# Layer 1's score pass on stretches of eight groups, and a ring of one-hots one group shorter in all three score passes

**Trace summary.** The page is one execution under the profiler, slowest core; times in us unless marked ns, Lnnn a source line. Parts: engine busy times, 40 slices in busy tenths (PEclk is TensorE's granted clock), DMA queues, the critical chain, the costliest instruction groups (busy, mean ns, idle before and its releaser), DMA issues. The chain is left out here.

```text
span 13186.7 us, 166398 instructions
## 1 busy us (share of the span) xinstructions
PE 6864.3 (52%) x37699; PEld 5993.2 (45%) x37700; DVE 6678.6 (51%) x22176; ACT 1992.1 (15%) x5857; POOL 6970.5 (53%) x7263
## 2 busy tenths in 40 slices
PE   5555444445554555200194555656666566655545
PEld 4544333335554555200143455545655466654444
DVE  7444355555555555300164555656666444445555
ACT  0222100001110111000021111222222211111112
POOL 2555556646664666677404555335554455545554
PEclk9999955556666666555596777878887555557777
DMA  0000111111111111200043222111111211123322
GB/s 9 1 1 1 28 40 44 44 40 42 42 42 41 42 43 42 44 8 7 13 157 91 73 75 74 58 39 36 39 38 40 58 39 40 40 60 80 81 80 77
DMA packets 423918, 610.80 MB, mean 46 GB/s; under 512 B 170931, under 2 KB 300039, under 8 KB 423031
## 3 DMA queue, kind: packets, MB, share of 16 engines
q0 software_dynamic: 258560, 488.38, 14.5%
q1 hardware_dynamic: 164691, 114.44, 3.0%
q10 hardware_dynamic: 292, 3.41, 0.1%
HBM read 516.73 MB, written 89.02 MB: 46 GB/s over the span
## 5 line engine op out<-in xcount | busy, mean ns | idle before, releaser
L979 POOL DMA_INDIRECT hop_rows<-hops,src_gather x1568 | 1482.8, 946 | 1075.7 <-issue 438.9
L1022 PE MATMUL hop_sums<-hop_rows,hop_weighted 128*128 x4992 | 1144.6, 401 | 923.8 <-DVE k_x L1069 575.3
L1022 PEld LDWEIGHTS hop_sums<-hop_rows,hop_weighted 128*128 128x128 f32 x4992 | 996.9, 297 | 1013.3 <-issue 1011.8
L1309 POOL DMA_INDIRECT l_pass_rows<-related,k_dst_typed x832 | 789.5, 949 | 1173.1 <-POOLq L72 484.8
L1309 POOL DMA_INDIRECT l_pass_rows<-left_table,k_dst_other x832 | 797.4, 958 | 916.4 <-DVE l_pass_terms L1665 502.6
L1309 POOL DMA_INDIRECT l_pass_rows<-key_table,k_src_other x832 | 787.8, 947 | 724.9 <-DVE l_pass_scores L1606 344.0
L1788 POOL DMA_INDIRECT l_weigh_rows<-row_table,l_weigh_ring x832 | 807.7, 971 | 650.8 <-ACT l_weigh_ring L1752 406.3
L626 POOL DMA_INDIRECT src_sorted<-src_scatter_records,src_scatter_places x784 | 753.0, 960 | 590.3 <-DVE src_scatter_places L614 374.1
L1403 PE MATMUL l_pass_sums<-l_pass_zero 128*128 128x272 bf16 (+1 forms) x1210 | 261.1, 305 | 1421.0 <-DVE l_total L1497 1033.6
L979 POOL DMA_INDIRECT hop_rows<-in_x,src_gather x784 | 743.8, 949 | 477.6 <-issue 223.6
L1172 POOL DMA_INDIRECT dst_sorted<-rec,dst_places x784 | 803.5, 1025 | 309.2 <-issue 261.8
(11 more groups left out here) (452 smaller groups left out, 18827.2 us busy)
## 6 DMA issues: line engine op xcount, KB each, us to landing
related<-l_tables_rows SPq DMA_DIRECT2D x50, 1024.0 KB
hop_rows<-hops,src_gather POOLq DMA_INDIRECT x1568
l_pass_rows<-related,k_dst_typed POOLq DMA_INDIRECT x832
l_pass_rows<-left_table,k_dst_other POOLq DMA_INDIRECT x832
l_pass_rows<-key_table,k_src_other POOLq DMA_INDIRECT x832
l_weigh_rows<-row_table,l_weigh_ring POOLq DMA_INDIRECT x832
src_sorted<-src_scatter_records,src_scatter_places POOLq DMA_INDIRECT x784
hop_rows<-in_x,src_gather POOLq DMA_INDIRECT x784
```

Of the source, the lines that this page charges most:

```text
L979: nc.gpsimd.indirect_dma_start(rows[:, s * G + g, :], None, table_in, bass.IndirectOffsetOnAxis(ap=o.gather[:, c:c + 1], axis=0),).then_in ...
L1022: last = nc.tensor.matmul(sums[:, b, g, :], weighted[:, s % SLOTS, g, :], rows[:, bass.ds(slots[g], 1), :], start=True, stop=True)
L1309: nc.gpsimd.indirect_dma_start(rows[:, s, g, :], None, table, bass.IndirectOffsetOnAxis(ap=index[:, c:c + 1], axis=0),).then_inc(got[s], 16)
```

**Old kernel.**

| what | value |
|---|---|
| time, median of 3 runs | 13182.63 us |
| the profiled execution's own time | 13188.54 us |
| its span in the trace | 13186.7 us, 166398 instructions |
| PE busy | 6864.3 us (52%) |
| DVE busy | 6678.6 us (51%) |
| ACT busy | 1992.1 us (15%) |
| POOL busy | 6970.5 us (53%) |
| mean granted TensorE clock | 0.696 of full speed |
| DMA, software queue (gathers, scatters) | 258560 packets, 488.38 MB, 14.5% of 16 engines' span |

**Task.**

```python
# layer 1: e is a score per edge and head, softmax over the edges that share dst
e = (q[dst] * kt).sum(-1) * relation_pri[edge_type] * scale
m = jax.ops.segment_max(e, dst, num_segments=n)
ex = jnp.exp(e - m[dst])
denom = jax.ops.segment_sum(ex, dst, num_segments=n)
a = ex / denom[dst]
agg = jax.ops.segment_sum(a[..., None] * vt, dst, num_segments=n)
# layer 2: leaky_relu(x_l[src] + x_r[dst], 0.2) weighed by att, softmax over dst
# layer 3: q[src] . k[dst], softmax over src (segment_max over src), sum over dst
# layer 0: three hops of segment_sum(edge_weight * z[col], row)
```

**Change tried.** The score pass of layer 1 is called with `wg` = 8, so its `lag` is 14, and its ring of gathered rows, `lag + 1`, has 15 groups where it had 11. The ring of one-hots is `lag + 1` groups in all three passes, where it was `lag + 2`. `mark` for group n waits until ScalarE has widened group n - hots. The flags `begins` and the scratch tile `picked` are bf16, and the constants `before` and `ones` live only as long as the sort; `countb` is gone.

```diff
@@ make_constants
-            nc.vector.tensor_copy(k.countb[:], k.count[:])
@@ read_breaks
-    turned = ps("turned", [TQ, 2, 512])
+    turned = ps("turned", [TQ, 2, 512], BF16)
-            last = nc.tensor.transpose(turned[...], o.begins[...], k.ident[:])
+            last = nc.tensor.transpose(turned[...], o.begins[...], k.identb[:])
@@ softmax_pass
-    hots = lag + 2
+    hots = lag + 1
     ring = lag + 1 if values_at is not None else 4
-        picked = sb("picked", [P, 2, strips])
+        picked = sb("picked", [P, 2, strips], BF16)
@@ graph_network
-        k.before = sb("before", [P, P])
-        k.countb = sb("countb", [P, P], BF16)
-        k.ones = sb("ones", [P, P])
-            o.begins = sb(f"{n}_begins", [P, CH])
+            o.begins = sb(f"{n}_begins", [P, CH], BF16)
+            k.before = sort.enter_context(nc.sbuf_tensor("k_before", [P, P], F32))
+            k.ones = sort.enter_context(nc.sbuf_tensor("k_ones", [P, P], F32))
@@ layer 1's call of softmax_pass
-                         k.x, None, False, total, (k.x[:], x_home), None, 4, "l1_pass")
+                         k.x, None, False, total, (k.x[:], x_home), None, 8, "l1_pass")
```

More of the change, by code:

```diff
@@ L844, in _ @@
         for q in range(QT):
-            last = nc.tensor.transpose(turned[:, q // 4, q % 4 * P:(q % 4 + 1) * P], o.begins[:, q * TQ:(q + 1) * TQ], k.ident[:])
+            last = nc.tensor.transpose(turned[:, q // 4, q % 4 * P:(q % 4 + 1) * P], o.begins[:, q * TQ:(q + 1) * TQ], k.identb[:])
         last.then_inc(turned_ok, 1)
@@ L2913, in graph_network @@
         row_table = dram("row_table", [NPD, 2 * D + HEADS3])
-        make_constants(nc, k)
         with ExitStack() as sort:
+            k.before = sort.enter_context(nc.sbuf_tensor("k_before", [P, P], F32))
+            k.ones = sort.enter_context(nc.sbuf_tensor("k_ones", [P, P], F32))
+            make_constants(nc, k)
             by_dst.block_base = sort.enter_context(nc.sbuf_tensor("dst_block_base", [P, CH], F32))
```

**Estimate beforehand.** Three score passes were taken to be bounded by waits in hand-offs between VectorE, TensorE and ScalarE, no engine full. 13182.6 - 120 (longer stretch) + 150 (ring, layer 2) + 20 (ring, layers 1 and 3) gave about 13230 us, between 13030 and 13400.

**After the run.** The edit saved 0.73% of the run time.

| | before | after |
|---|---|---|
| time, median of 8 runs each | 13179.61 us (13169.89 to 13193.22) | 13084.1 us (13077.72 to 13092.87) |
| ratio, 95% interval | | 0.9927 (0.9916 to 0.9937) |
| gathers of layer 1's pass, first to last | 1476.8 us | 1380.4 us |
| gathers of layer 2's pass | 1533.7 us | 1496.1 us |
| gathers of layer 3's pass | 1377.4 us | 1409.8 us |

The kernel is 0.7% faster. The spans of the gathers (first to last start of a pass's `DMA_INDIRECT`, read at its line) sum up the change: -96.4, -37.6 and +32.4 us, together -101.6 us, beside -96.1 us for the whole profiled span. What stands before, between and behind the passes moved by a few us.

A forecast was written before the change was run, and what follows sets the result against it.

The forecast's parts named there:

- the longer stretch in layer 1: Layer 1's score pass: 26 stretches of eight groups instead of 52 of four, minus 120 us net.
- VectorE's work saved: Layer 1: each removed stretch saves VectorE 3.5 us of work, mostly a dozen small operations that don't grow with length.
- The scans: Layer 1: four VectorE scans per stretch, 0.48 us apiece, claimed to double with the stretch's length.
- The waits saved: Layer 1: each of 26 removed stretches saves 2 us of waiting.
- The deeper pipeline: End of layer 1's pass: four more slots of pipeline cost some 20 us.
- the price of the shorter ring: One-hot ring one group shorter in all three passes: plus 150 us likeliest in layer 2, 20 us for layers 1 and 3.
- Half of this hides in the stall behind it: Layer 2: VectorE's 6.95 us idle hides half the 4.5 us delay, leaving 2.2 us on every second group.
- The late mark: Layer 2: VectorE's mark waits for ScalarE's widening, which comes behind its Relu, and would be 4.5 us late.
- the forecast at full strength: Layer 2: 2.2 us charged to each of 104 groups, every second one, giving plus 230 us.
- The forecast's own rival: Ring's extra wait falls wholly into existing stalls, only the longer stretch's gain remains: 13060 us; chance of faster 0.36.
- The 0.36 given to a faster kernel: Whole kernel: chance of 0.36 that the change makes it faster by over 0.2%.
- The 16-bit begins, the scratch tile and the freed constants: The 16-bit begins, shorter constants and their freed memory lie off the path: zero.

**Why the prediction was wrong.**

The change did two things to the time: it made layer 1's stretches twice as long, and it made the ring of one-hots one group shorter in all three passes. The forecast was 13230 us, slower by 50 us; measured was 13084 us, faster by 96 us.

**The main cause is the longer stretch in layer 1.** The forecast for it was -120 us; the pass got 96.4 us shorter. With the old ring in layers 2 and 3 and the long stretch in layer 1 the kernel ran at 0.9888 of the time before, while with the 16-bit tiles and freed constants alone it stood at 0.9996 and with the shorter ring alone at 1.001. The mechanism was right; two of its three sizes were off. (1) VectorE's work saved was put at 3.5 us a stretch; the durations of the dropped operations do sum to about that (88 us over 26 stretches), but small operations overlap their neighbours, and VectorE's busy time fell by 42.7 us, 1.6 us each. The scans, which were to double with the length, went from 0.48 to 0.74 us, which saved a little more than forecast. (2) The waits saved were put at 2 us each; they were 53.7 us, 2.1 us each, as forecast. (3) The deeper pipeline was charged 20 us at the end of the pass; the time from the last gather of layer 1 to the first of layer 2 went from 180.1 to 181.3 us. The size also differs by chip: on one where the kernel before took 13439 us, the same stretch gave 148 us, and there the waits saved were 99 us, 3.8 us each; why is not known. The longer stretch also brings layer 1 a ring of gathered rows of 15 instead of 11 groups; with nearly all gathers left out, where that ring holds nothing up, layer 1's pass still got 109 us shorter.

**The step that failed is the price of the shorter ring.** With one group fewer in the ring, VectorE marks a group only once ScalarE has widened one more, and the forecast read a delay of 4.5 us from one place in layer 2. "Half of this hides in the stall behind it", it said, and charged 2.2 us to every second group, which made +150 us for layer 2 as the likeliest and +20 us for the two others. The late mark was seen rightly: VectorE does wait 381 us at the mark in layer 2 of the changed kernel. But its other waits fell by more (its idle time in the pass went from 604.3 to 565.6 us), and the pass got 37.6 us shorter. With the shorter ring as the only change the kernel took 13451.9 us beside 13439.0 us: layer 2 39 us shorter than with the old ring, layer 3 55 us longer, layer 1 unchanged. So the ring's price is 13 us in the whole (0 to about 25 us), not 170.

**Why the wait costs nothing in layer 2.** The stall behind the mark was taken for something that hides half of a delay. It is a hold that covers nearly all of it: in half of layer 2's hand-offs TensorE's signal came over 1 us late, mostly while GpSimd was 4 us or more into a burst of gathers, and it came free with a median of 1.7 us behind the burst's end. At the very place that the forecast read, the delayed mark could by that reading be made at 9315.3 us, while the scan behind it was held until 9318.40 us by the signal of a transpose that was over at 9314.07 us. With nearly all gathers left out no signal was late, the three passes ran at 5.12, 5.19 and 4.40 us a group instead of 7.1, 7.4 and 6.7 (part of that is GpSimd's own time for the gathers, 5.0 us a group), and there the shorter ring did cost layer 2 64 us. That is still 0.31 us a group; the forecast at full strength, 2.2 us on every second group, was 1.1. Reading one pair of marks in the timeline and multiplying it by 104 oversized it by more than three times.

**Why layer 2 became shorter and not only equal** can't come from an added wait with all durations fixed; a duration must have changed. Two things did. In the kernel with the shorter ring alone, GpSimd's gathers of layer 2 came in 42 bursts of four and 64 of eight where they came in 5 and 80 with the old ring (1300 us of the pass each), and a burst of four ends before most signals are late. The mean lateness of layer 2's transposes and own-row products went with it, from 1.7 to 1.1 us (1100 us of the pass each, signals without a record counted as on time); between the kernel before and the changed one it went from 1.8 to 1.1 us. The granted clock rose from 0.75 to 0.82, and TensorE's weight loads took 840 instead of 890 us. Which of the two carries the 39 us was not separated. In layer 3 bursts of four did not become more (11 with the old ring, 9 with the new), the mean lateness stayed (2.5 and 2.6 us), the granted clock too (0.52 and 0.51), and the pass became longer; that fits, but what sets layer 3's 55 us was not tested, and without the gathers its sign turned. It stays open.

**The forecast's own rival came closest.** It said that the ring's wait falls wholly into stalls that exist already and only the longer stretch remains, with 13060 us; measured was 13084 us. The 0.36 given to a faster kernel was too little, for the trace before had the sign of it: waits of up to 8.15 us with a DMA named as releaser, at places where the code waits for a transpose that had ended 7 us earlier by the record. The 6.95 us that the forecast used stood in such a row.

The 16-bit begins, the scratch tile and the freed constants were put at zero and measured at 0.9996 of the time before.

**What to carry to other kernels.**

When all engines of a pass stand half idle, don't simply add up a delay found between two engines in the timeline: ask first what the delayed engine waits for next, and whether that moves at all. A wait whose named releaser is not in the code's own waits can mark a late signal. Here such holds made the ring's new wait free, and it had a price of 64 us in layer 2 once they were gone. Count the price of small operations by the busy time of the engine (a union), not by the sum of their durations: here 1.6 us a stretch, not 3.5.

**What was not expected of the hardware.**

In this kernel TensorE's semaphore updates came up to some ten us (11.8 at most, for the transposes and own-row products) behind the work they report while GpSimd issued indirect gathers of 128 rows each, 1.25 us apart. In layer 1 of the kernel before, four signals of matmuls that were over at 7715.12, 7716.28, 7716.39 and 7716.62 us by the record all arrived between 7723.28 and 7723.48 us, 2.1 us behind the last gather's issue; updates of VectorE and ScalarE arrived on time meanwhile (at 7714.71, 7716.94), and over 7200 to 8300 us none of their 1375 recorded ones was late. Without the gathers the mean lateness of TensorE's was 0.01 us. What within a gather holds them (its descriptors, its rows landing) was not tried, and since the ends of matmuls are modelled, the trace can't tell whether the signal alone is held or the last step of the work with it.

The loading of code is not the cause: in 7400 to 8000 us the kernel without those gathers moved 54 packets on the two instruction queues (the kernel before 40), and no signal was late. This agrees with the Trainium skill, page "Runtime: NRT & Kernel Launch", section "Instruction fetch mechanics", which says that the sequencer streams a long program on its own and that crossing a block's boundary is mostly hidden.

```profile
q8 instruction: 30, 0.49, 0.3%
q14 instruction: 24, 0.20, 0.1%
```
